# Four graph layers on one core: slots packed tile after tile, a ring of two gather batches, and layer 0's own score part chosen by predicated copies

**Trace summary.** The page is one execution under the profiler, slowest core; times in us unless marked ns, Lnnn a source line. Parts: engine busy times, 40 slices in busy tenths (PEclk is TensorE's granted clock), DMA queues, the critical chain, the costliest instruction groups (busy, mean ns, idle before and its releaser), DMA issues. The chain is left out here.

```text
span 9159.5 us, 81520 instructions
## 1 busy us (share of the span) xinstructions
PE 4636.6 (51%) x15032; PEld 2873.8 (31%) x15032; DVE 5551.9 (61%) x12293; ACT 1513.1 (17%) x2839; POOL 6243.5 (68%) x5810
## 2 busy tenths in 40 slices
PE   6288888733333323332332326777777743344332
PEld 5133333323333222222222223333333333333332
DVE  6399999867777466665566664555555244444443
ACT  1311111121111211111211112111111210000002
POOL 2566666547777477775677772777777278888885
PEclk9688888855555555555555555999999755555555
DMA  2433323444444344444444442555556134444445
GB/s 76 136 60 59 59 59 59 51 127 107 103 103 106 63 106 104 107 104 75 102 104 107 106 92 68 167 167 166 167 166 164 30 34 36 36 36 36 36 36 106
DMA packets 772600, 830.57 MB, mean 91 GB/s; under 512 B 383602, under 2 KB 603301, under 8 KB 771366
## 3 DMA queue, kind: packets, MB, share of 16 engines
q0 software_dynamic: 340464, 557.70, 32.2%
q1 hardware_dynamic: 432054, 272.00, 10.3%
HBM read 594.62 MB, written 234.61 MB: 91 GB/s over the span
## 5 line engine op out<-in xcount | busy, mean ns | idle before, releaser
L1718 POOL DMA_INDIRECT big<-table_layer,idx_L x2688 | 2589.7, 963 | 951.7 <-issue 818.2
L2353 POOL DMA_INDIRECT sums_by_source<-msg,to x896 | 1419.9, 1585 | 286.6 <-issue 236.1
L1737 PE MATMUL own_ps_L<-of_tile_L,big 50*128 50x4 f32 x1368 | 313.4, 350 | 2355.6 <-DVE fade_L L1819 2338.0
L942 POOL DMA_INDIRECT big<-table_layer,idx_L x912 | 947.8, 1039 | 480.8 <-issue 297.4
L1737 PEld LDWEIGHTS own_ps_L<-of_tile_L,big 50*128 50x128 f32 x1368 | 303.3, 324 | 2437.8 <-issue 2419.7
L1957 POOL DMA_INDIRECT big<-table_layer,from x904 | 879.2, 973 | 275.5 <-issue 268.5
L1988 PE MATMUL ps<-big,w 128*128 128x512 f32 x1792 | 867.5, 630 | 0.0
L1840 DVE TENSOR_TENSOR_SCAN big<-h,products_L 128x1122 f32<-128x1122 f32 x336 | 837.1, 2491 | 29.3 <-issue 2.8
L1005 PE MATMUL sums_L<-h,ident 128*128 128x512 f32 x1344 | 726.2, 691 | 160.1 <-DVE h L1087 160.1
L1729 PE MATMUL psH_L<-w,h 128*128 128x256 f32 x1638 | 694.4, 605 | 27.9 <-DMA h<-in_edges 27.9
L1834 DVE TENSOR_TENSOR products_L<-products_L,big 128x512 f32<-128x512 f32 x672 | 681.2, 1059 | 0.0
(11 more groups left out here) (417 smaller groups left out, 7619.5 us busy)
## 6 DMA issues: line engine op xcount, KB each, us to landing
hidden_edge_parts<-big SPq DMA_DIRECT2D x117, 640.0 KB
big<-table_layer,idx_L POOLq DMA_INDIRECT x3600, 2.6
h<-in_edges SPq DMA_DIRECT2D x117, 320.0 KB
hidden_edge_parts<-big SPq DMA_DIRECT2D x39, 768.0 KB
h<-in_edges SPq DMA_DIRECT2D x42, 384.0 KB
table_layer<-xr SPq DMA_DIRECT2D x49, 298.0 KB, 2.9
big<-table_layer,from POOLq DMA_INDIRECT x904
sums_by_source<-msg,to POOLq DMA_INDIRECT x896
```

Source lines behind the costliest of these rows:

```text
L942: G.indirect_dma_start(out=g[b][:, u, s, :], out_offset=None, in_=table, in_offset=bass.IndirectOffsetOnAxis(ap=at, axis=0)).then_inc(gath ...
L1718: G.indirect_dma_start(out=ring[b][:, s, :], out_offset=None, in_=tab1_d[l], in_offset=bass.IndirectOffsetOnAxis(ap=idx[q][:, at + s:at + ...
L1737: last = PE.matmul(own_ps[:, c * B:(c + 1) * B], own1T[:, c * P:(c + 1) * P], of_tile[b % 2][:, :], start=True, stop=True)
L2353: G.indirect_dma_start(out=sum_d[s], out_offset=bass.IndirectOffsetOnAxis(ap=to[u][:, s:s + 1], axis=0), in_=msg[u][:, s, :], in_offset=No ...
```

**Starting point.**

| | us |
|---|---|
| median of 3 runs | 9161.55 (9156.0 to 9163.85) |
| profiled execution | 9161.28 |
| its span | 9159.5 |
| busy: PE / PEld | 4636.6 (51%) / 2873.8 (31%) |
| busy: VectorE (DVE) | 5551.9 (61%) |
| busy: ScalarE (ACT) | 1513.1 (17%) |
| busy: GpSimd (POOL) | 6243.5 (68%) |

**Task.**

```python
# layer 0, per edge e of type et: weights, scores of 4 heads x 5 confounders
xi, xj = xt[et, dst], xt[et, src]                       # xt = x @ W[type]
scores = leaky_relu(concat(xi, xj) . att_vectors)
alpha  = scores . softmax(confounder_probs)
a      = softmax of alpha over the edges of one (type, dst)
out    = segment_sum(xj * a * importance[et], dst) + x @ W[0] + bias
# layer 1, three times: graph attention over the edges of one dst
e   = leaky_relu(alpha_s[src] + alpha_d[dst]); alpha = softmax of e per dst
out = segment_sum(xs[src] * alpha, dst) + bias
# layer 2: an MLP on concat(x[src], edge_attr), mean over dst, an MLP on the nodes
# layer 3: by source
agg = segment_sum(scaled[ts], hs); out = relu((agg / sqrt(deg)) @ W.T)
out_final = layernorm(x + out)
```

**Patch.** A tile now takes as many slots as its largest node has edges, at least four, with no rounding. Layer 0 and layer 2 still work on items of four. While layer 0 runs, ScalarE places each item's slot records (position of the source, tile, lift, target of the sum) in a window at their packed place, and SyncE stores the window; the item records are stored back and fetched again. Layers 1 and 3 read the packed slot records. Their turns are of 32 slots: in layer 1 two batches of 16 in a ring of two buffers where there were four, at least 25 turns; an item of slots can span two tiles, so the one-hot of tiles is by slot, the column that is kept for a tile is read into a register, and layer 3's TensorE takes the rows of each slot's tile from `h`. Layer 0's own score part, chosen among four types by four additions and one maximum over the types, is chosen by a compare, one copy and three predicated copies.

```diff
-HSTEP = 16
-HTURNS = 13
-EC2 = HTURNS * 4 * HSTEP
+HSTEP = 17
+HTURNS = 24
+RING = 2
+EC2 = HTURNS * RING * HSTEP
 SLOTS = B * S
-CHUNKS, FIRST = (6, 5, 5, 5), (0, 6, 11, 16)
+CHUNKS, FIRST = (6, 5), (0, 6)
 NE = 3 * HTURNS * sum(CHUNKS) * P
 NEP = NE + CHUNKS[0] * P
 STG = 4
 PADI = 48
+PADF = 128
...
-R_SRC, R_EID, R_SUM, R_ANY, R_J, R_IDX, R_TYPE = 0, S, 2 * S, 3 * S, 4 * S, REC, REC + S
+R_POS, R_J, R_LIFT, R_SUM, FW = 0, 1, 2, 3, 4
+R_EID, R_AT = FW * S, FW * S + 1
...
-    pos_d = dram("positions_of_sources", [P, GMAX * S], i32)
+    flat_d = dram("slot_records", [P, GMAX * S, FW], i32)
...
+                V.tensor_scalar(cntf[:, 2:3], dmax[:, :], float(S), None, ALU.max)
...
-                V.tensor_scalar(tripi[:, 2:3], totals[:, 0:1], float(4 * B - 1), float(4 * B * (HTURNS + 1)), ALU.add, ALU.max)
+                V.tensor_scalar(tripi[:, 2:3], totals[:, 2:3], float(RING * SLOTS - 1), float(RING * SLOTS * (HTURNS + 1)),
+                                ALU.add, ALU.max)
+                V.tensor_scalar(tripi[:, 3:4], totals[:, 2:3], float(U * S - 1), None, ALU.add)
...
-                V.tensor_scalar(trips[:, 1:2], tripi[:, 2:3], (4 * B).bit_length() - 1, None, ALU.arith_shift_right)
+                V.tensor_scalar(trips[:, 1:2], tripi[:, 2:3], (RING * SLOTS).bit_length() - 1, None, ALU.arith_shift_right)
+                V.tensor_scalar(trips[:, 2:3], tripi[:, 3:4], (U * S).bit_length() - 1, None, ALU.arith_shift_right)
...
+                    V.tensor_tensor(rec[:, :, R_AT].rearrange("p (q u) -> p q u", u=IPC), bc(chunk[:, 5, at], 2, IPC),
+                                    bc(iotaI[:, :], 1, QG), ALU.add)
...
+        def turns_of_slots(eng):
+
+            return eng.value_load(trips[0:1, 2:3], min_val=1, max_val=(GMAX - PADI) // U)
...
-                    def fetch(i, b):
+                    def fetch_indices(i, b):
                         g0 = i * U + b * B
                         sp.wait_ge(rec_read[b], i + 1)
-                        sp.dma_start(rec[b][:, :, :], rec_d[:, ds(g0, B), :]
-                                     ).then_inc(rec_in[b], 16)
-                        if T > 1:
-                            sp.dma_start(idx[b][:, :, :], rec0_d[:, ds(g0, B), 0:S]
-                                         ).then_inc(rec_in[b], 16)
-                            sp.dma_start(mask[b][:, :, :].rearrange("p (u s) t -> p u (s t)", u=B),
-                                         rec0_d[:, ds(g0, B), S:S + S * T].bitcast(fp32)
-                                         ).then_inc(rec_in[b], 16)
-
-                        sp.wait_ge(rec_in[b], (i + 1) * 16 * NREC)
+                        sp.sem_inc(gate_s, 1)
+                        sp.dma_start(idx[b][:, :, :], rec0_d[:, ds(g0, B), 0:S]).then_inc(idx_in[b], 16)
+                        sp.dma_start(mask[b][:, :, :].rearrange("p (u s) t -> p u (s t)", u=B),
+                                     rec0_d[:, ds(g0, B), S:S + S * T].bitcast(fp32)).then_inc(rec_in[b], 16)
+
+                    def fetch(i, b):
+                        sp.wait_ge(slots_out[b], i * 32 + 32)
+                        sp.sem_inc(gate_s, 1)
+                        sp.dma_start(rec[b][:, :, :], rec_d[:, ds(i * U + b * B, B), :]).then_inc(rec_in[b], 16)
+                        sp.wait_ge(rec_in[b], (i + 1) * 32)
                         sp.sem_inc(gate_s, 1)
                         for u in range(B):
                             j = sp.value_load(rec[b][0:1, u, R_J:R_J + 1], min_val=0, max_val=NT)
@@ -908,28 +939,34 @@
 
                     def store(i, b):
 
-                        sp.wait_ge(pos_ok[b], i + 2)
+                        sp.wait_ge(win_ok[b], i + 1)
                         sp.sem_inc(gate_s, 1)
-                        sp.dma_start(pos_d[:, ds((i * U + b * B) * S, B * S)], posb[b][:, :]).then_inc(pos_out[b], 16)
+                        base = sp.value_load(spot[b][0:1, B:B + 1], min_val=0, max_val=(GMAX - PADI) * S)
+                        sp.dma_start(rec_d[:, ds(i * U + b * B, B), :], rec[b][:, :, :]).then_inc(slots_out[b], 16)
+                        sp.wait_ge(slots_out[1 - b], (i + b) * 32 + 32)
+                        sp.sem_inc(gate_s, 1)
+                        sp.dma_start(flat_d[:, ds(base, SLOTS), :], win[b][:, :, :]).then_inc(slots_out[b], 16)
 
                     for b in range(2):
-                        sp.sem_inc(pos_out[b], 16)
+                        sp.sem_inc(slots_out[b], 32)
+                        fetch_indices(0, b)
                         fetch(0, b)
                     n = turns(sp)
...
                     with sp.Fori(0, n) as i:
                         for b in range(2):
+                            fetch_indices(i + 1, b)
+                            store(i, b)
                             fetch(i + 1, b)
-                            store(i, b)
...
-                        pool.wait_ge(rec_in[b], (i + 1) * 16 * NREC)
+                        pool.wait_ge(idx_in[b], (i + 1) * 16)
...
-                        act.wait_ge(pos_out[b], i * 16 + 16)
-                        A.activation(posb[b][:, :].rearrange("p (u s) -> p u s", s=S), g[b][:, :, :, A0], ACT.Copy
-                                     ).then_inc(pos_ok[b], 1)
                         A.activation(sc[b][:, :, :, :], sc[b][:, :, :, :], ACT.Exp).then_inc(weighed, 1)
+                        A.activation(rec[b][:, :, 0:FW * S].rearrange("p u (s w) -> p u s w", w=FW)[:, :, :, R_POS],
+                                     g[b][:, :, :, A0], ACT.Copy).then_inc(pos_ok[b], 1)
                         act.wait_ge(shr_arg, k + 1)
                         A.activation(shrink[b][:, :, :, :], shrink_arg[:, :, :, :], ACT.Exp).then_inc(shr_ok, 1)
+                        act.wait_ge(slots_out[b], i * 32 + 32)
+                        act.sem_inc(gate_a, 1)
+                        at = [act.value_load(spot[b][0:1, u:u + 1], min_val=0, max_val=SLOTS - S) for u in range(B)]
+                        A.activation(flat(win[b][:, :, :]).bitcast(u16), flat(padw[:, :, :]).bitcast(u16), ACT.Copy)
+                        A.drain()
+                        for u in range(B):
+                            A.activation(flat(win[b][:, ds(at[u], S), :]).bitcast(u16), rec[b][:, u, 0:FW * S].bitcast(u16),
+                                         ACT.Copy)
+                            last = A.drain()
+                        last.then_inc(win_ok[b], 1)
...
                         if T > 1:
-                            for u in range(B):
-                                V.tensor_tensor(zt[:, u, :, :].rearrange("p s (t w) -> p s t w", t=T),
-                                                bc(ob[b][:, u, :].rearrange("p (t w) -> p t w", t=T), 1, S),
-                                                bc(mask[b][:, u * S:(u + 1) * S, :], 3, ZW), ALU.add)
+                            V.tensor_scalar(is_type[:, :, :], mask[b][:, :, :], 0.0, None, ALU.is_equal)
+                            V.tensor_copy(z[:, :, :, :], bc(ob[b][:, :, 0:ZW], 2, S))
                             dve.drain()
-
-                            V.tensor_reduce(z[:, :, :, :].rearrange("p u s w -> p (u s) w"),
-                                            zt[:, :, :, :].rearrange("p u s (t w) -> p (u s) w t", t=T), AX.X, ALU.max)
-                            dve.drain()
+                            for t in range(1, T):
+                                V.copy_predicated(z[:, :, :, :].rearrange("p u s w -> p (u s) w"),
+                                                  bc(is_type[:, :, t], 2, ZW),
+                                                  bc(ob[b][:, :, t * ZW:(t + 1) * ZW], 2, S))
+                                dve.drain()
                         dve.wait_ge(gathered[b], (i + 1) * 16 * S * B)
-                        if T > 1:
-                            V.tensor_tensor(z[:, :, :, :], z[:, :, :, :], g[b][:, :, :, D:D + ZW], ALU.add)
-                        else:
-                            V.tensor_tensor(z[:, :, :, :], bc(ob[b][:, :, :], 2, S), g[b][:, :, :, D:D + ZW], ALU.add)
+                        V.tensor_tensor(z[:, :, :, :], z[:, :, :, :], g[b][:, :, :, D:D + ZW], ALU.add)
...
+                        dve.wait_ge(slots_out[b], i * 32 + 32)
+                        V.tensor_tensor(spot[b][:, 0:B], rec[b][0:1, :, R_AT], rec[b][0:1, 0:1, R_AT].to_broadcast([1, B]),
+                                        ALU.subtract)
+                        V.tensor_copy(spot[b][:, B:B + 1], rec[b][0:1, 0:1, R_AT])
...
-                NB, NQ = 4, 2
+                NB, NQ = RING, 2
+                PB = NB // NQ
                 counting = count is not None
                 with ExitStack() as ph:
-                    idx = [sb(f"idx_{tag}{q}", [P, NB // NQ * SLOTS], i32, ph) for q in range(NQ)]
-                    jl = [sb(f"tile_lift_{tag}{q}", [P, NB // NQ * B, 2], i32, ph) for q in range(NQ)]
-                    of_tile = [sb(f"of_tile_{tag}{v}", [NTP, B], fp32, ph) for v in range(2)]
```

(106 more changed lines are left out.)

120 lines of the change are left out of this document (63 added, 57 removed).

**After the run.** Run time went down by 3.3%.

The changed kernel takes 8857.04 us (median; 8846.92 to 8862.78) against 9159.27 us (9148.58 to 9163.85): a ratio of 0.967, 95% interval 0.966 to 0.9681, 302 us less. The forecast was 8740 us, a gain of 420 us; 302 / 420 = 0.72 of it came.

The account below looks back on a forecast made before the run. GpSimd was taken to bound layer 1's gathers, with scatters setting layer 3's cost, and VectorE layer 0. 9160 - 181 (layer 3) - 190 (layer 1) - 60 (layer 0) + 10 (setup) gave about 8740 us, range 8620 to 8900.

Parts of the forecast that it names:

- 25 turns: Layers 1 and 3: packing by slots gives 25 turns of 32, 800 slots where 896 were.
- Layer 3, -181 us: Layer 3's scatters: 96 fewer at 1.88 us each, 181 us less.
- Layer 0, -60 us: Layer 0's score part on VectorE: predicated copies, less slot bookkeeping, save 1.1 us a batch, about 60 us in 56 batches.
- Layer 1, -190 us: Layer 1's gathers: 360 us less at GpSimd's pace, about 170 given back by 75 rounds of 42.4 us, leaving 190.
- Setup and the stretches between, +10 us: Outside the layers' own terms: setup grows by some 10 us.
- A 26th turn: Layers 1 and 3: with 26 turns instead of 25 the total would be near 8880 us.
- The way to slower: Window stores and record refetches chain serially: layer 0's batches 30 us, layer 1's rounds 48, about 9240 us; slower 0.04.

**Why the prediction was right in kind and too large in size.**

The main cause of the measured gain is the number of slots: 25 turns of 32, 800 slots, in place of 896. With each tile's slots rounded up to four again and all else of the change kept, the kernel took 9511 us in place of 8857, slower than the 9159 us before the change. Those 654 us are 182.5 in layer 3 (1494.1 back to 1676.6 us, 96 scatters of 1.9 us) and 471 in layer 1. The rest of the change, taken together, costs 352 us: in layer 1 the ring of two and the new records cost 400 (3973 us where the kernel before took 3573 for the same 2688 gathers), and the edits in layers 0 and 3 give some of it back.

- **25 turns.** Forecast from the number of edges (782 slots at least) and a guess that uneven degrees add some fifteen, and right. Layer 1 runs at least 25 turns whatever the count; that layer 3 ran 25 shows that the degrees added at most 18. The guess was good, but nothing in the rows supported it.
- **Layer 3, -181 us.** Measured -197. GpSimd bounds it, and the scatters that went gave their full time, 182.5 us. The other 14 us were not foreseen and come with the edits beside the slots.
- **Layer 0, -60 us.** Measured -50. The kind holds: five small instructions (2.1 us a batch; 2.5 was forecast) took the place of 4.0 us on VectorE, and with the old choice put back alone layer 0 grew by 59 us. That the number came out near is in part luck: by "VectorE bounds layer 0" alone, 1.9 us in each of 56 batches would have been 105 us. Of the 1.9 us, 0.7 became a new wait for TensorE's sums, which the forecast had not asked for, and 0.15 idle time between the copies; the other edits of layer 0 cost some 9 us where the forecast had 0.4 x 56 = 22.
- **Layer 1, -190 us.** Measured -71. This is the term that was mis-sized; its mechanism held. The forecast reckoned the round of a buffer in a ring of two (fetch of records 2.8, 16 gathers 20.1, landing 2.3, VectorE's batch 16.2 "plus about 1 us for new small operations and register loads") at 42.4 us, and the round is 44.3. The fetch came as forecast, the gathers with their landing took 22.7 us for 22.4; VectorE's batch grew by 2.5 us and not by 1. In the forecast's own sum 44.3 us gives -360 + 75 x 4.2 = -45 us, beside the -71 measured, so the longer round is enough, and more, for the 119 us that were missing. The 2.5 us are the four register loads that pick the kept columns, 0.63 us each (a load of 298 ns, two steps of 183 and 23 ns, and what lies between). They queue behind four older loads that had run beside ScalarE's exponentials, so all eight together stand 4.9 us ahead of the first product, where 2.4 us stood. With these four loads left out, and a constant column copied in their place, the kernel took 8663 us, 194 us less, and layer 1's last pass ran at 20.9 us a batch instead of 22.4.
- **The ring.** With four buffers and the same eight loads, and even 32 slots more per pass, the kernel took 8751 us, and layer 1's last pass ran at 20.25 us a batch beside 20.17 before the change. In a ring of two a buffer waits for its own sums and then for its records, so every microsecond that VectorE's batch grows is a microsecond more per round of two batches; in the ring of four that growth cost the last pass less than 0.1 us a batch. A ring of four without the four loads was not run.
- **Setup and the stretches between, +10 us.** Measured +19, of which 10.5 lie between layer 1's last gather and layer 3's first scatter; why stays open.

Two figures beside the forecast don't follow from its own terms. A 26th turn is 32 scatters of 1.88 us and three rounds of 42.4 us, 187 us more, which makes 8927 us and not 8880. The way to slower, layer 0's batches at 30 us for 24 and rounds of 48 us for 42.4, adds 56 x 6 + 75 x 5.6 = 756 us, which makes about 9500 us and not 9240. Neither came: layer 0 took 24.2 us a batch, and the round 44.3 us.

The Trainium skill (DMA: Bandwidth & Descriptors, Latency and other measured facts) gives a floor of about 600 ns for a `tensor_load`. The load's own row is half of that here, 298 ns, but the distance from one loaded value to the next is 0.63 us, which agrees with the page. Four loads at the page's figure are, as an estimate, 2.4 us a batch, where the gap grew by 4.93 - 2.38 = 2.55 us. The same section speaks of a fixed cost of about 2 us for a DMA. The fetch of slot records issued at 4719.13 us let VectorE go on at 4720.84, 1.7 us later, which is near it.

**What to carry to other kernels.**

When a ring is shortened, write out the round of one buffer with every register load in it: GpSimd's pace holds only while round / buffers is below it, and here it was 44.3 / 2 = 22.2 us against 20.1. Count a register load at 0.6 us of its engine's queue, and ask which wait runs beside the ones that are there: here four loads (2.4 us) just filled the wait for the exponentials, and the next four stood in the open. Where a stage is bound by the count of indirect DMAs, as layer 3 at 1.9 us each, dropping some is worth their full time. And where a change carries several edits, put each back alone: here layer 1's ring of two with its new records cost 400 of the 654 us that the packing brought.

**What the runs showed of the hardware.**

- Loads of values into VectorE's registers appear neither as busy time nor as a wait for an engine: the page shows "issue" idle before the next instruction (4.93 us), and only the queue's own rows (`TENSOR_LOAD` 298 ns, `FUSED_REGOPS` 183 ns, `SEQ_ASSERT` 23 ns) tell what it was; from one value to the next it is 0.63 us.
- A predicated copy of 128 x 320 fp32 took 535 ns, a plain copy of the same shape 292 ns (0.6 to 1.2 ms of the changed kernel):

```profile
L1074 DVE COPY_PREDICATED z_L<-h,own_L 128x320 f32<-128x320 int32 x75 | 40.2, 535 | 5.5
...
L1071 DVE COPY z_L<-own_L 128x320 f32<-128x320 f32 x25 | 7.3, 292 | 0.0
```
